# Split loads under a limit, a reordered beginning and later scaling in a fused attention and feed-forward block

## The edit

The gate and up weights of a block, loaded by one DMA of 512 KB, come by two of 256 KB; the query weights come in four and the keys' and values' in two. SyncE waits for earlier loads before it issues a further one: four weight loads are under way at first, three from block 4 on. VectorE sums the query weights k block by k block, ScalarE casts them in halves. In the beginning ten warm-up matmuls run ahead of the spreading of the scales and four behind it (three and nine before), VectorE clears their operand, the normalization is done in halves of columns, VectorE casts the first gate weights and ScalarE both halves of the transposed input (the other way round before), and the bias matmul moves behind the first gate matmuls. From block 4 on, VectorE scales block n + 2 ahead of its attention piece, instead of block n + 3 behind it.

```diff
--- before.py
+++ after.py
@@ -13,7 +13,7 @@
 CORES = 8
 P = 128
 EPS = 1e-5
-WARM_UP, WARM_UP_MORE = 3, 9
+WARM_UP, WARM_UP_MORE = 10, 4
 GATE, UP, DOWN = 0, 1, 2
 
 
@@ -39,7 +39,7 @@
 
 
     STEADY = 4
-    SCALE_AT = {n: [n + 3] for n in range(4, NBLK - 3)}
+    SCALE_AT = {n: [n + 2] for n in range(4, NBLK - 2)}
     SPLIT_AT = {n: [n + 2] for n in range(4, NBLK - 2)}
     DN_AT = {n: [n - 1] for n in range(4, NBLK - 3)} | {NBLK - 3: [NBLK - 4, NBLK - 3], NBLK - 2: [NBLK - 2, LAST]}
     DN_SCALED_BY_ACT = range(2, NBLK)
@@ -62,6 +62,10 @@
     def gu_count(n, m):
 
         return 2 * n + m + 1 if n < BY_MATRIX else BY_MATRIX + n + 1
+
+    def hi_count(n, m):
+
+        return gu_count(n, m) - 1
 
     with ExitStack() as ctx:
         def sb(name, shape, dt=F32):
@@ -122,6 +126,7 @@
 
 
         KB_HALVES = (slice(0, KB // 2), slice(KB // 2, KB))
+        COL_HALVES = (slice(0, E // 2), slice(E // 2, E))
         x_turned = [b.rearrange("p (kb t) -> p kb t", t=T) for b in (ps_y[:, 0], ps_u[:, 1])]
 
         scale_ps = ps_scale[:, 0:NBLK * SCALES].rearrange("p (n s) -> p n s", n=NBLK)
@@ -131,19 +136,22 @@
                       (1, slice(E // 2, E), ps_scale[:, 0:E // 2])]
 
         x_in = [sem(f"x_in{t}") for t in range(TILES)]
-        gu_in = [sem(f"gu_in{n}") for n in range(NBLK)]
+        gate_in = [sem(f"gate_in{n}") for n in range(NBLK)]
+        up_in = [sem(f"up_in{n}") for n in range(NBLK)]
         dn_in = [sem(f"dn_in{n}") for n in range(NBLK)]
-        up0_in, scales_in, bias_in, wkv_in, wq_in, stored = (
-            sem(s) for s in ("up0_in", "scales_in", "bias_in", "wkv_in", "wq_in", "stored"))
+        kv_in = [sem(f"kv_in{i}") for i in range(2)]
+        q_in = [sem(f"q_in{kb}") for kb in range(KB)]
+        scales_in, bias_in, stored = (sem(s) for s in ("scales_in", "bias_in", "stored"))
 
         warm_up_set, eps_set, ones_set, row_cleared, ident_set, ln_ops, sqrt_done, centred, xn_act_done, xn_dve_done, t_done = (
             sem(s) for s in ("warm_up_set", "eps_set", "ones_set", "row_cleared", "ident_set", "ln_ops", "sqrt_done", "centred",
                              "xn_act_done", "xn_dve_done", "t_done"))
-        xhi_act_done, xhi_dve_done, xlo_done, ones_r_set, bias_hi_done, bias_lo_done = (
-            sem(s) for s in ("xhi_act_done", "xhi_dve_done", "xlo_done", "ones_r_set", "bias_hi_done", "bias_lo_done"))
+        xhi_done, xlo_done, ones_r_set, bias_hi_done, bias_lo_done = (
+            sem(s) for s in ("xhi_done", "xlo_done", "ones_r_set", "bias_hi_done", "bias_lo_done"))
 
         scale_spread, scale_copied = (sem(s) for s in ("scale_spread", "scale_copied"))
-        gu_scaled, gu_hi_done, gu_lo_done = (sem(s) for s in ("gu_scaled", "gu_hi_done", "gu_lo_done"))
+        gu_scaled, gate0_hi_done, gu_hi_done, gu_lo_done = (
+            sem(s) for s in ("gu_scaled", "gate0_hi_done", "gu_hi_done", "gu_lo_done"))
         dn_scaled_dve, dn_scaled_act, dn_hi_done, dn_lo_done = (
             sem(s) for s in ("dn_scaled_dve", "dn_scaled_act", "dn_hi_done", "dn_lo_done"))
         wkv_hi_done, wkv_lo_done, wq_summed, wq_hi_done, wq_lo_done = (
@@ -166,27 +174,69 @@
 
         @block.sync
         def _(sp):
-            def load_gate_up(n):
-                sp.dma_start(w_raw[:, n, GATE:UP + 1], w_all[n, :, GATE:UP + 1]).then_inc(gu_in[n], 16)
+
+
+            def load_gate(n):
+                sp.dma_start(w_raw[:, n, GATE], w_all[n, :, GATE]).then_inc(gate_in[n], 16)
+
+            def load_up(n):
+                sp.dma_start(w_raw[:, n, UP], w_all[n, :, UP]).then_inc(up_in[n], 16)
 
             def load_down(n):
                 sp.dma_start(w_raw[:, n, DOWN], w_all[n, :, DOWN]).then_inc(dn_in[n], 16)
 
+            def load_keys_values(half):
+                sp.dma_start(wkv[:, KB_HALVES[half]], wkv_all[:, KB_HALVES[half]]).then_inc(kv_in[half], 16)
+
+            def load_queries(kb):
+                sp.dma_start(wq_raw[:, kb], wq[:, kb]).then_inc(q_in[kb], 16)
+
             for t in range(TILES):
                 sp.dma_start(acc[:, t], x_tiles[t]).then_inc(x_in[t], 16)
-            sp.dma_start(w_raw[:, 0, GATE], w_all[0, :, GATE]).then_inc(gu_in[0], 16)
-            sp.dma_start(w_raw[:, 0, UP], w_all[0, :, UP]).then_inc(up0_in, 16)
-            load_gate_up(1)
-            load_gate_up(2)
+            load_gate(0)
+            load_up(0)
+            load_gate(1)
+            load_up(1)
+            sp.wait_ge(gate_in[0], 16)
+            load_gate(2)
+            sp.wait_ge(up_in[0], 16)
+            load_up(2)
+            sp.wait_ge(gate_in[1], 16)
             load_down(0)
-            load_gate_up(3)
+            sp.wait_ge(up_in[1], 16)
+            load_gate(3)
+            sp.wait_ge(gate_in[2], 16)
+            load_up(3)
+            sp.wait_ge(up_in[2], 16)
+            load_keys_values(0)
+            sp.wait_ge(dn_in[0], 16)
+            load_keys_values(1)
+            sp.wait_ge(up_in[3], 16)
+            load_queries(0)
+            sp.wait_ge(kv_in[0], 16)
             load_down(1)
-            sp.dma_start(wkv[:], wkv_all).then_inc(wkv_in, 16)
-            sp.dma_start(wq_raw[:], wq).then_inc(wq_in, 16)
-            for n in range(4, NBLK):
-                load_gate_up(n)
+            sp.wait_ge(kv_in[1], 16)
+            load_queries(1)
+            sp.wait_ge(q_in[0], 16)
+            load_queries(2)
+            sp.wait_ge(dn_in[1], 16)
+            load_queries(3)
+            sp.wait_ge(q_in[1], 16)
+            load_gate(4)
+            sp.wait_ge(q_in[2], 16)
+            load_up(4)
+            sp.wait_ge(q_in[3], 16)
+            load_down(2)
+            for n in range(5, NBLK):
+                sp.wait_ge(gate_in[n - 1], 16)
+                load_gate(n)
+                sp.wait_ge(up_in[n - 1], 16)
+                load_up(n)
+                sp.wait_ge(dn_in[n - 3], 16)
                 load_down(n - 2)
+            sp.wait_ge(gate_in[LAST], 16)
             load_down(LAST - 1)
+            sp.wait_ge(up_in[LAST], 16)
             load_down(LAST)
             for i, (t, cols, _) in enumerate(OUT_PIECES):
                 sp.wait_ge(acc_done, i + 1)
@@ -202,9 +252,9 @@
             def transpose_half(half):
                 for t in (1, 0):
                     if t:
-                        pe.wait_ge(xn_dve_done, 1)
+                        pe.wait_ge(xn_dve_done, half + 1)
                     else:
-                        pe.wait_ge(xn_act_done, 1)
+                        pe.wait_ge(xn_act_done, half + 1)
                     for i in range(KB // 2):
                         kb = KB_HALVES[half].start + i
                         last = pe.transpose(x_turned[half][:, i, t * P:(t + 1) * P], xn[:, t, kb * P:(kb + 1) * P], ident[:])
@@ -231,7 +281,8 @@
                 for i, (kb, a, w) in enumerate(parts):
                     if i == 0:
                         pe.wait_ge(wkv_hi_done, 1)
-                        pe.wait_ge(wq_hi_done, 1)
+                    if i < KB and kb % (KB // 2) == 0:
+                        pe.wait_ge(wq_hi_done, kb // (KB // 2) + 1)
                     if i == 2 * KB:
                         pe.wait_ge(wkv_lo_done, 1)
                         pe.wait_ge(wq_lo_done, 1)
@@ -245,17 +296,20 @@
                                                (gu_lo, xT_hi, GATE, False, False), (gu_hi, xT_lo, GATE, False, True),
                                                (gu_hi, xT_lo, UP, False, False), (gu_lo, xT_hi, UP, False, True)):
                     ps_m, done = (ps_g, g_done) if m == GATE else (ps_u, u_done)
-                    if first:
-                        pe.wait_ge(gu_hi_done, gu_count(0, m))
+                    if first and m == GATE:
+                        pe.wait_ge(gate0_hi_done, 1)
+                    elif first:
+
+                        pe.wait_ge(bias_lo_done, 1)
+                        spread_biases(0)
+                        pe.wait_ge(gu_hi_done, hi_count(0, UP))
                     if w is gu_lo:
                         pe.wait_ge(gu_lo_done, gu_count(0, m))
                     if xt is xT_lo and m == GATE:
                         pe.wait_ge(xlo_done, 2)
                     for kb in range(KB):
-                        if first and m == GATE and kb == 0:
-                            pe.wait_ge(xhi_dve_done, 1)
-                        if first and m == GATE and kb == KB // 2:
-                            pe.wait_ge(xhi_act_done, 1)
+                        if first and m == GATE:
+                            pe.wait_ge(xhi_done, kb // (KB // 2) + 1)
                         last = pe.matmul(ps_m[:, 0, 0:T], w[:, 0, m, kb * P:(kb + 1) * P], xt[:, kb, :],
                                          start=first and kb == 0, stop=final and kb == KB - 1)
                     if final:
@@ -265,7 +319,7 @@
                 for m, ps_m, done, freed in ((GATE, ps_g, g_done, silu_done), (UP, ps_u, u_done, hlo_done)):
                     if n >= 2:
```

(78 more changed lines are left out.)

## The program it belongs to

```python
def _layernorm(x, axis=-1, eps=1e-05):
    m = jnp.mean(x, axis=axis, keepdims=True)
    v = jnp.var(x, axis=axis, keepdims=True)
    return (x - m) / jnp.sqrt(v + eps)
...
        q = jnp.einsum('bse,edh->bsdh', x, Wq) + bq
        k = jnp.einsum('bse,edh->bsdh', x, Wk) + bk
        v = jnp.einsum('bse,edh->bsdh', x, Wv) + bv
        k = jnp.repeat(k, SCALE, axis=-1)
        v = jnp.repeat(v, SCALE, axis=-1)
        scores = jnp.einsum('bsdh,bseh->bsde', q, k) / np.float32(np.sqrt(D))
        attn = jax.nn.softmax(scores, axis=-1)
        out = jnp.einsum('bsde,bseh->bsdh', attn, v)
        return out.reshape(x.shape[:-1] + (EMB,))
...
            wdq = (wq.reshape(N // BS, BS, K // BS, BS) * w_scale[:, None, :, None]).reshape(N, K)
            return xdq @ wdq.T
...
        g = linear_dsv3(xf, w1, w1_scale)
        u = linear_dsv3(xf, w3, w3_scale)
        h = jax.nn.silu(g) * u
        y = linear_dsv3(h, w2, w2_scale)
...
    xn = _layernorm(x, axis=-1)
    x = x + _L0_attn_ref(xn, L0_attn_Wq, ...) + _L0_ffn_ref(xn, L0_ffn_w1, ...)
```

## The kernel as it stood

| what | before |
|---|---|
| time, median of 2 runs | 82.21 us |
| profiled execution | 82.37 us, span of its slowest core 80.3 us |
| busy: TensorE, VectorE, ScalarE, GpSimd | 73.7, 63.7, 56.2, 58.7 us |
| granted TensorE clock | full in all 40 slices |
| data moved | 13.77 MB; 314 to 375 GB/s in most slices between 10 and 40 us |
| chain that ended last | TensorE 62%, ScalarE 15%, GpSimd 9%, DMA 4% |

### One profiled run, no edit

How to read it: one execution, slowest core, us unless ns; L and a number is a source line. 1 busy time by engine, 2 the same in 40 slices (tenths; PEclk the granted TensorE clock), 3 DMA queues, 4 the chain that set the end, 5 groups by cost and what they waited for, 6 DMA issues and landing times.

```text
span 80.3 us, 1381 instructions; the slowest of 8 cores (79.4 to 80.3 us)
## 1 busy us (share of the span) xinstructions
PE 73.7 (92%) x474; PEld 64.5 (80%) x474; DVE 63.7 (79%) x82; ACT 56.2 (70%) x125; POOL 58.7 (73%) x45
## 2 busy tenths in 40 slices
PE   2579979999999999999999999999999899999970
PEld 0043749999898898989898989898798889889860
DVE  0068499992597992799999999699899997599670
ACT  1615569999304099996959595999999899994100
POOL 6170156999999149999897979809779998999300
PEclk9999999999999999999999999999999999999999
DMA  0989999999999999999998000000000000000025
GB/s 0 220 208 272 343 288 318 346 320 318 312 371 375 314 318 347 338 354 317 336 287 247 32 0 0 0 0 0 0 8 0 0 0 0 0 0 0 8 80 182
DMA packets 5240, 13.77 MB, mean 171 GB/s; under 512 B 589, under 2 KB 882, under 8 KB 5106
## 3 DMA queue, kind: packets, MB, share of 16 engines
q1 hardware_dynamic: 5184, 13.63, 53.5%
q10 hardware_dynamic: 50, 0.06, 0.5%
HBM read 13.16 MB, written 0.52 MB: 170 GB/s over the span
## 4 chain that ended last, share of the span: by engine, by line
PE 62%; ACT 15%; POOL 9%; DMA 4%; issue 4%; DVE 2%; ACTq 1%
PE ps_g L274 17%; PE ps_u L274 14%; PE ps_y L289 14%; ACT w_raw L386 6%; POOL gu_lo L471 6%; PE ps_g L200 5%; DMA scale_row<-scales 4%; POOL dn_lo L476 3%; PE ps_g L238 3%; PE ps_kv L238 3%; PE ps_u L259 2%; ACT dn_hi L396 2%; ACT L411 2%; ACT L459 2%; ACT h_hi L417 1%
## 5 line engine op out<-in xcount | busy, mean ns | idle before, releaser
L471 POOL TENSOR_TENSOR gu_lo<-w_raw,gu_hi 128x1024 fp32r<-128x1024 f32 x10 | 24.6, 2457 | 2.8 <-ACT gu_hi L379 2.8
L476 POOL TENSOR_TENSOR dn_lo<-w_raw,dn_hi 128x512 fp32r<-128x512 f32 x14 | 19.2, 1372 | 5.1 <-ACT dn_hi L396 5.1
L386 ACT ACTIVATE w_raw<-w_raw,scale 128x128 f32<-128x128 f32 x48 | 15.4, 398 | 0.0
L501 POOL TENSOR_TENSOR gu_lo<-w_raw,gu_hi 128x512 fp32r<-128x512 f32 x8 | 10.2, 1297 | 5.6 <-ACT gu_hi L373 5.6
L379 ACT CAST gu_hi<-w_raw 128x1024 fp32r<-128x1024 f32 x10 | 10.5, 1046 | 3.2 <-DVE w_raw L578 3.2
L578 DVE TENSOR_TENSOR w_raw<-w_raw,ps_scale 128x1024 f32<-128x1024 f32 x10 | 12.0, 1212 | 0.0
L289 PE MATMUL ps_y<-dn_hi,h_hi 128*128 128x512 f32 x26 | 10.3, 395 | 0.0
L289 PE MATMUL ps_y<-dn_hi,h_lo 128*128 128x512 f32 x26 | 10.3, 395 | 0.0
L289 PE MATMUL ps_y<-dn_lo,h_hi 128*128 128x512 f32 x26 | 10.1, 389 | 0.0
L274 PE MATMUL ps_g<-xT_hi,gu_lo 128*128 128x256 f32 x52 | 8.8, 291 | 0.5 <-POOL gu_lo L471 0.4
L396 ACT CAST dn_hi<-w_raw 128x512 fp32r<-128x512 f32 x14 | 8.7, 622 | 0.4
(11 more groups left out here) (118 smaller groups left out, 141.4 us busy)
## 6 DMA issues: line engine op xcount, KB each, us to landing
w_raw<-w_all SPq DMA_DIRECT2D x13, 512.0 KB, 15.6
w_raw<-w_all SPq DMA_DIRECT2D x16, 256.0 KB, 15.0
wq_raw<-wq SPq DMA_DIRECT2D x1, 1024.0 KB, 12.8
acc<-x SPq DMA_DIRECT2D x2, 256.0 KB, 4.1
wkv<-wkv_all SPq DMA_DIRECT2D x1, 512.0 KB, 10.1
out<-acc SPq DMA_DIRECT2D x1, 256.0 KB, 2.1
out<-acc SPq DMA_DIRECT2D x2, 128.0 KB, 1.9
bias_raw<-biases ACTq DMA_DIRECT2D x1, 54.0 KB
```

Of the source, the lines that this page charges most:

```text
L386: last = nc.scalar.mul(w, w, scale[:, n, s:s + 1])
L471: nc.gpsimd.tensor_tensor(gu_lo[:, n % GU_RING], w_raw[:, n, GATE:UP + 1], gu_hi[:, n % GU_RING].bitcast(F32), ALU.subtract).then_inc(gu_l ...
L476: nc.gpsimd.tensor_tensor(dn_lo[:, n % DN_RING], w_raw[:, n, DOWN], dn_hi[:, n % DN_RING].bitcast(F32), ALU.subtract).then_inc(dn_lo_done, 1)
L501: nc.gpsimd.tensor_tensor(gu_lo[:, n, m], w_raw[:, n, m], gu_hi[:, n, m].bitcast(F32), ALU.subtract).then_inc(gu_lo_done, 1)
```

## Measured

New time over old: 1.054, so slower.

| | before | after |
|---|---|---|
| time, median | 82.37 us (10 runs) | 87.49 us (11 runs) |
| ratio, with its 95% interval | | 1.054 [1.050, 1.059] |
| span of the slowest core in the profiled execution | 80.3 us | 85.6 us |

The change made the kernel slower by 5.4%; forecast were 81.8 us. The ratio compares undisturbed executions only.

What follows compares the result with a forecast made beforehand. TensorE, busy 92% of the span, was taken as the bound. Sum: 82.2 - 0.8 (beginning) + 0.5 (middle) - 0.1 (query sums), supply costing nothing, = 81.8 us, between 81.0 and 82.7.

Steps and rivals of the forecast that it cites:

- supply: Weight loads: three of 256 KB under way at 2.1 us would carry 370 GB/s, the queue moved about 340; cost nothing.
- the strongest rival: Loads: few, smaller ones deliver so little that query weights and scaled blocks come over a microsecond late; 83.0 us.
- earlier sums of the query weights: Query weights, summed earlier under the new loads: a gain of 0.1 us at most.
- The beginning: Kernel start: earlier transposes and casts let the up matmuls start near 11.1 us instead of 11.92 us; 0.8 us gained.
- The later scaling: Middle: scaling ahead of exp's scores delays them to 50.7 us; two TensorE waits for ScalarE's casts grow, 0.5 us lost.

## Review

### Why the prediction was wrong

**The main cause.** The change made the kernel slower, 87.49 us instead of 82.37, where 81.8 us were forecast. The limit on loads under way, four at first and three from the first query load on, starves the kernel before block 4. On chips that granted TensorE about 0.85 of its clock, the kernel before took 88.0 us; with only the loads exchanged for the new ones it took 92.79 us. The changed kernel with all waits between the small loads taken away took 0.993 of the kernel before, and with the waits kept from block 4 on only, 0.988. With eight loads under way, and six from block 4 on, it took 0.990. In the changed kernel, at full clock, VectorE stands 5.0 us before the down weights of block 1 and 1.2 us before the last query weights, and on core 3 TensorE needs 19.76 us from block 1 to block 4 instead of 16.20 us.

**The step that failed: supply.** The prediction divided three loads of 256 KB by 2.1 us, the landing time of the store of 256 KB at the kernel's end, got 370 GB/s, and put the supply at nothing. Its cost measured 3.6 us on core 3 between block 1 and block 4. A weight load among others took 3.8 us and a query load 5.2 us. Three under way, divided by these times, are 3 x 0.262 MB / 5.2 us = 151 GB/s while the query weights come and 3 x 0.262 MB / 3.8 us = 207 GB/s behind them; core 3 took in 125 GB/s from 20 to 26 us and 228 GB/s from 26 to 34 us. With eight and six under way the rate was 249 to 341 GB/s from 17 us until the loads ended, and the loss was gone. The Trainium skill, "DMA: Bandwidth & Descriptors", section "Latency and other measured facts", says that HBM access latency grows from 0.2 us on average to 2 us at high load. The trace agrees in direction: landing took 2.1 us for the store at the end, which has no load and only two smaller stores beside it, and 3.8 us for a load with others on all eight cores. No run here has a load by itself, so how much of the difference is load against store, and how much is the company, stays open.

**The side that was named as the strongest rival was the right one, and undersized.** The prediction gave 83.0 us for few, smaller loads that come over a microsecond late. The stretch from block 1 to block 4 grew by 3.6 us on core 3, and by 6.8 us on core 7, 1.4 us of it by the clock. The size by itself had no part in it: loads of 256 KB with no limit ran at 318 to 359 GB/s. The Trainium skill, "DMA: Bandwidth & Descriptors", section "Bandwidth", asks for at least 1 MiB in one DMA for 75% of the peak, beside figures of loads issued from GpSimd. These runs, which issue from SyncE, differ: loads a quarter of that size, issued without waits, moved as much as the large ones. The 0.1 us forecast for the earlier sums of the query weights did not come either, as the last sum waited 1.2 us for its load on core 3.

**Why a slow supply cost so much.** Before the change the queue moved 314 to 375 GB/s in most slices from 10 us on and ran ahead of the need. The changed kernel has 16 weight loads to take in before it can finish keys, values and queries, and the order moves the down weights of block 1 behind keys, values and the first queries. VectorE's order is fixed: scaling them comes ahead of the product of block 1, so one late load holds the product, ScalarE's cast and TensorE's up matmuls of block 3, which need a PSUM buffer that block 1 sets free. From block 4 on the limit by itself did no harm, once no limit stood before it: in that run, at a clock of 0.85, three under way delivered 217 to 231 GB/s where a block needs 165 to 185. In the changed kernel, whose loads are behind by then, the loss reaches past the start of block 4: on four cores VectorE waits 0.5 to 1.3 us for the load of block 4, and on the same four TensorE waits 0.4 to 1.2 us at block 4 for the low part.

**A cost that the prediction did not have: the clock.** On core 7, the slowest, TensorE stood still for 1.8 us and, ahead of the first line below, for 2.7 us, and the granted clock fell to its lower level of 1.2 GHz (a mean of 0.58 from 30 to 34 us):

```profile
29.62 0.74 PE L289 MATMUL ps_kv<-wqkv_hi,xT_hi 128*128 128x384 f32 x2 [2.72 <-ACT wqkv_hi L417]
30.15 1.48 PE L289 MATMUL ps_kv<-wqkv_hi,xT_lo 128*128 128x384 f32 x4
```

Four of these matmuls took 1.48 us; on core 3, at full clock, 0.86 us. From the first of these four to the second tile's first weight matmul core 7 took 3.3 us and core 3 1.86 us: 1.4 us. The stall came first, from the supply; the clock made it longer.

**The beginning: right in kind, a little too small.** 0.8 us were forecast, for an earlier cast of the first up weights. The first up matmul started 1.09 us earlier on core 3, block 1 1.08 us. VectorE's copy of the first gate weights took 0.43 us, from SBUF, where its cast out of PSUM before had taken 0.69 us, and so the scaling of the up weights behind it came sooner. With the loads of the kernel before, the computing part as a whole gained 1.0 and 1.3% in two jobs at a granted clock of 0.85.

**The later scaling: the stall came elsewhere.** The prediction put 0.5 us on ScalarE's exp, whose scores now stand behind a scaling on VectorE. They do, but on core 3 they were done at 53.33 us and ScalarE was free only at 53.55 us, so that term is zero. Instead TensorE waits 0.78 us at block 6, the first block whose scaling stands behind the key products, and block 4 to block 13 takes 40.46 us instead of 39.53 us on core 3. It costs the kernel's time only where the slowest core has it: on core 7 that stretch took 39.27 us, without such a wait. When the change was run again, the slowest core had a wait of 1.19 us at block 4, from the late load, and one of 0.75 us at block 6, and took 41.82 us for the stretch. Putting the scaling back changed nothing at a clock of 0.85; its worth at full clock is argued from this wait, not shown.

**Left open.** The repeated change was slower by 6.9%, the first by 5.4%; by the medians of all executions these are 6.9% and 6.2%, and why they differ was not settled. The cost of the early waits alone, between two kernels that differ in nothing else, was not measured at one clock. The key, value and query weights came in pieces under the limit, and their rate was low in pieces even without one (see the last section); no run limits the loads and leaves these whole, so how much of the early loss is theirs is not shown.

### What to carry to other kernels

A limit on loads under way is a limit on the rate: divide the bytes under way by the landing time of a load among its neighbours, on all cores, and hold it against what the stage needs, not against what the whole kernel needs on average. Take the landing time from a stretch under load, as the store at the end of this kernel landed in little over half the time. It isn't a constant: it was 3.8 us with three or four under way and 5.3 us with six to eight. The stage where a prefetch has not built a lead yet is the one to check first, and there above all the loads that an in-order engine takes ahead of work on the critical path.

### What the runs showed of the hardware

Where the key, value and query weights came in pieces, the rate had a hole while they were carried, with no limit on the loads as well. Stretches of core 4, two of the change without waits, then the same two of the change with the loads of before:

```profile
14.00:16.00 2.00, 2.00 (x19) 2.00 (x18) 1.40 (x3) 1.99 (x5) 2.00 (x3) 1.00 0.90 210
16.00:18.00 2.00, 2.00 (x18) 2.00 (x18) 0.49 (x1) 0.05 (x1) 2.00 (x2) 0.95 0.92 267
```

```profile
14.00:16.00 2.00, 2.00 (x19) 2.00 (x18) 1.96 (x5) 1.85 (x6) 2.00 (x2) 1.00 1.03 321
16.00:18.00 2.00, 2.00 (x18) 2.00 (x18) 1.13 (x3) 1.68 (x5) 2.00 (x3) 0.90 1.04 336
```

210 and 267 GB/s against 321 and 336, at a DMA share of 0.90 and more on this core; on the slowest core a slice had 86 GB/s, and with eight then six under way 78. The DMA engines are busy and move less. Gate and up loads of the same 256 KB don't show it. The cause was not tried.

In two jobs the mean granted clock was about 0.85, and the kernel before took 88.0 us in them for 82.4. The rows show a full clock at first and 0.81 from about 17 us on, while TensorE was busy without a pause. The Trainium skill, "TensorE: Matmul & The Clock Gate", section "Seeing it yourself", tells of a peak-current limiter that sets 13/16 of the clock when several cores of a die run dense matmuls; 0.81 agrees with that, but the jobs at full clock ran the same matmuls on all eight cores without it. In the slower jobs TensorE's slower pace seems to have hidden the small waits: the changed kernel with the loads of before had none at block 6. That is argued, as this kernel was not run at full clock. A stall that depends on who is just in time must be measured at the clock at which it was seen.
